# All units ahead of f's leaf products, every second copy on VectorE, y's rows in PSUM, the projection ahead of f's folds

**Trace summary.** The page is one execution under the profiler, slowest core; times in us unless marked ns, Lnnn a source line. Parts: engine busy times, 40 slices in busy tenths (PEclk is TensorE's granted clock), DMA queues, the critical chain, the costliest instruction groups (busy, mean ns, idle before and its releaser), DMA issues.

```text
span 154.8 us, 2559 instructions; the slowest of 8 cores (147.4 to 154.8 us)
## 1 busy us (share of the span) xinstructions
PE 126.6 (82%) x757; PEld 83.7 (54%) x759; DVE 98.7 (64%) x529; ACT 88.5 (57%) x228; POOL 58.3 (38%) x65
## 2 busy tenths in 40 slices
PE   5599679597957419999979999799887996668994
PEld 1046443443431217778657766568784553426993
DVE  1552144828727759778799999977827757963312
ACT  2524762431992642766689876875805793589100
POOL 7310360373814507558949386080000540005000
PEclk9999999857995555799999999999999999655699
DMA  3959999999999995399899958000000099920001
GB/s 88 254 120 249 243 291 353 329 329 339 329 332 365 331 350 201 64 294 243 277 273 342 287 205 290 0 4 0 2 0 0 13 290 272 425 126 4 0 0 34
DMA packets 8093, 30.76 MB, mean 199 GB/s; under 512 B 992, under 2 KB 4624, under 8 KB 5008
## 3 DMA queue, kind: packets, MB, share of 16 engines
q0 software_dynamic: 3456, 26.05, 51.1%
q1 hardware_dynamic: 3888, 4.24, 10.5%
q10 hardware_dynamic: 736, 0.31, 0.7%
HBM read 30.44 MB, written 0.16 MB: 198 GB/s over the span
## 4 chain that ended last, share of the span: by engine, by line
DVE 36%; PE 34%; ACT 15%; DMA 8%; issue 5%; SPq 1%; ACTq 0%; DVEq 0%
DVE g L361 14%; PE ps L801 7%; PE ps L917 7%; DVE ps L376 6%; DVE g L398 6%; DMA g<-in_w1b,idx 5%; PE ps L717 4%; ACT g L609 3%; ACT pT L590 3%; DMA tab_s<-in_table 3%; PE ps L768 2%; ACT leafT L542 2%; PE ps L677 2%; PE ps L760 2%; DVE g L436 2%
## 5 line engine op out<-in xcount | busy, mean ns | idle before, releaser
L578 ACT ACTIVATE pt<-ps,nmax 128x512 f32<-128x512 f32 x32 | 22.0, 686 | 26.3 <-DVE nmax L376 26.2
L361 DVE CUSTOM_DVE_ANT_0 g<-g,ps 128x128 f32<-128x128 f32 x160 | 35.0, 281 | 0.0
L246 POOL TENSOR_TENSOR g<-g,act_h 128x1280 f32<-128x1280 f32 (+1 forms) x11 | 23.2, 2109 | 15.3 <-ACT act_h L663 14.5
L768 PE MATMUL ps<-cst,pt 128*128 128x128 f32 x136 | 25.3, 315 | 1.0 <-ACT pt L578 1.0
L227 POOL DMA_INDIRECT g<-in_w1b,idx x12 | 12.7, 1057 | 35.2 <-DVE idx L340 33.2
L590 ACT ACTIVATE pT<-ps 128x512 f32<-128x512 f32 x32 | 19.0, 593 | 10.5 <-PE ps L768 10.4
L376 DVE CUSTOM_DVE_ANT_0 ps<-ps,strip 128x512 f32<-128x512 f32 x32 | 22.2, 694 | 3.7 <-PE ps L760 3.6
L760 PE MATMUL ps<-ks,qs 32*128 32x512 f32 x32 | 16.9, 532 | 8.5 <-ACT pt L578 8.4
L801 PE MATMUL ps<-cst,g 128*128 128x128 f32 x132 | 18.9, 297 | 5.5 <-DVE ks L345 5.5
L768 PEld LDWEIGHTS ps<-cst,pt 128*128 128x128 f32 x136 | 16.5, 156 | 11.3 <-issue 8.8
L609 ACT ACTIVATE g<-g,act_h 128x128 f32<-128x128 f32 x72 | 22.3, 397 | 0.2
(11 more groups left out here) (128 smaller groups left out, 152.8 us busy)
## 6 DMA issues: line engine op xcount, KB each, us to landing
strip<-bias_t SPq DMA_DIRECT2D x2, 1240.0 KB, 10.4
nodes<-in_nw SPq DMA_DIRECT2D x1, 384.0 KB, 5.7
wk_s<-in_wk SPq DMA_DIRECT2D x1, 256.0 KB, 4.3
wq_s<-in_wq SPq DMA_DIRECT2D x1, 256.0 KB, 4.8
g<-in_w1b,idx POOLq DMA_INDIRECT x12, 10.6
g<-in_w2b,idx POOLq DMA_INDIRECT x12, 12.2
cst<-in_cf SPq DMA_DIRECT2D x1, 130.0 KB, 4.1
cbt<-in_cb ACTq DMA_DIRECT2D x1, 128.5 KB, 4.3
```

The costliest lines, as they stand in the source:

```text
L246: G.tensor_tensor(w, w, act_h[:, n, first:first + count].unsqueeze(2).to_broadcast([P, count, P]), ALU.mult).then_inc(S["mul2"], 1)
L361: last = V.tensor_tensor_reduce(out=w[:, k, :], in0=w[:, k, :], in1=rows, scale=1.0, scalar=0.0, op0=ALU.mult, op1=ALU.add, accum_out=hid[ ...
L578: A.activation(pt[:, r % 2, :], bank(SB_[r % 2]), ACT.Exp, scale=-1.0, bias=nmax[:, r:r + 1], accum_out=den[:, qt, h:h + 1]).then_inc(S["e ...
L768: last = T.transpose(quarter(TB[r % 2], k), pt[:, r % 2, k * P:(k + 1) * P], ident)
```

**Starting point.**

- time, median of 3: 156.23 us (156.08 to 156.30)
- the profiled execution: 156.56 us, its slowest core's span 154.8 us
- spans of the 8 cores: 147.4 to 154.8 us
- busy share: TensorE, VectorE, ScalarE, GpSimd: 82%, 64%, 57%, 38%
- granted TensorE clock, last 12 of 40 slices, tenths of full speed: 9 9 9 9 9 9 6 5 5 6 9 9
- DMA, last 12 slices, tenths: 0 0 0 0 9 9 9 2 0 0 0 1

**Reference program.**

```python
xn = _layernorm(x)                       # x: (4, 512, 128), 4 batches
x = x + attn(xn) + ffn(xn)

def attn(x):                             # H = 16 heads of D = 8, 512 keys
    q, k, v = heads(x @ w_qkv.T)
    s = softmax(q @ k.T * D ** -0.5 + compute_bias(N, N, rel_bias_table))
    return (s @ v) @ w_proj.T + b_proj

def ffn(x):
    xn = (x - mean) / sqrt(std + 1e-5)
    q, k, v = fff(xn, "q"), fff(xn, "k"), fff(xn, "v")      # relu leaves
    y = xn + softmax(q @ k.T / sqrt(128)) @ v
    return y + fff(y, "f")                                   # gelu leaves

def fff(x, t):                           # tree of depth 8, 256 leaves of width 16
    node = 0
    for _ in range(8):
        node = 2 * node + 1 + (x . nw[node] + nb[node] > 0)
    leaf = node - 255
    h = act(x @ w1[leaf] + b1[leaf])     # every row has its own w1, w2: (128, 16), (16, 128)
    return h @ w2[leaf] + b2[leaf]
```

**Change tried.** In front of f's leaf products all units are now worked off, and one unit more than before is begun ahead of f's tree. Of the later rings (27, 29, 31, 33) VectorE makes the copy that ScalarE made. ScalarE copies y's two tiles to PSUM, and f's products read them there, one whole tile on each side of the norm. GpSimd scales ten units of f's first tile and none of the second; VectorE scales ten of the second and adds them in pairs; ScalarE scales six of each. The second attention's value matmuls of the first three key tiles come ahead of v's last fold. The norm, the transposes and the projection come ahead of f's folds, with idle matmuls (`keep_busy`) between them.

```diff
--- before.py
+++ after.py
@@ -53,6 +53,11 @@
     if r < SECOND_AT:
         return r
     return None if r < SECOND_AT + QT else r - QT
+
+
+def by_vector(r):
+
+    return r > LEAF_END + 2 and r % 2 == 1
 
 
 def ring_of(u):
@@ -159,19 +164,19 @@
 
         TAB_B, NBQ_B, XC_B, XN_B, XR_B, XN2_B, ROWS_B = 1, 3, 6, 2, 3, 1, 5
         WARM_B = 7
-        LOGIT = {"k": ((2, 0), (3, 0)), "v": ((6, 0), (7, 0)), "f": ((5, 0), (6, 0))}
-        PATH = {"q": ((4, 0), (4, NQ)), "k": ((7, 0), (4, 0)), "v": ((6, 0), (7, 0)), "f": ((7, 0), (6, 0))}
-        ID_B = {"q": 6, "k": 4, "v": 7, "f": 5}
+        LOGIT = {"k": ((2, 0), (3, 0)), "v": ((6, 0), (7, 0)), "f": ((6, 0), (7, 0))}
+        PATH = {"q": ((4, 0), (4, NQ)), "k": ((7, 0), (4, 0)), "v": ((6, 0), (7, 0)), "f": ((6, 0), (7, 0))}
+        ID_B = {"q": 6, "k": 4, "v": 7, "f": 6}
         KB, QB, VB = (7, 6, 6, 6), (0, 7), 3
         SB_, TB, OB = (0, 1), (2, 3), 4
         FB = {"q": 6, "k": 7, "v": 6}
         LAST_B = 7
-        YB, YTB, ATB, PRB, RB = (6, 5), 7, 5, 6, (7, 0)
+        YB, YTB, ATB, PRB, RB = (6, 5), 7, 2, 3, (7, 6)
 
         S = {n: ctx.enter_context(nc.semaphore(n)) for n in (
             "d_xa d_xb d_c d_cb d_t d_nq d_n d_nb d_far d_wk d_wq d_wv d_w d_b d_u d_u2 d_out tab_ps tab_sb filled rt_in rt_mid "
             "rt_out ln_c ln_d ln_r ln_xn ln_xn2 zeroed nbd_ok nbq_ps nbq_sb xc_ps xc_sb xnT_ps xnT_sb xn2T_ps xn2T_sb "
-            "rows_ok logit bit path leaf id_ps idx_sb k_ps q_ps v_ps k_high q_high k_split q_split v_sb sc mx ex tp tpc "
+            "rows_ok logit bit path leaf id_ps idx_sb k_ps q_ps v_ps k_high q_high k_split q_split v_sb sc mx ex tp tpc tpv yrow "
             "pv rmat o4_sb turned rden norm attT_ps attT_sb proj red biased biased_v hid_ok hid_last mul1 mul2 scaled joined fold f_fold "
             "kq_sb v2_sb v2_last o2 y_sb yT_ps yT_sb g_act fin dv pl").split()}
         G1 = [ctx.enter_context(nc.semaphore(f"g1_in{i}")) for i in range(BUFS)]
@@ -280,9 +285,8 @@
                 fetch_in(n)
             for n in range(EARLY_TILES, TILES):
                 fetch_out(n)
-            for i in range(QT):
-                pool.wait_ge(S["g_act"], i + 1)
-                products(EARLY_TILES + i, LW // 2, LW // 2 - ACT_UNITS)
+            pool.wait_ge(S["g_act"], 1)
+            products(EARLY_TILES, 0, POOL_UNITS)
 
         @block.vector
         def _(dve):
@@ -446,6 +450,7 @@
             g = g2[n % BUFS]
             V.tensor_tensor(g[:, 0:half], g[:, 0:half], g[:, half:2 * half], ALU.add).then_inc(S["joined"], 1)
             row_max(LEAF_END)
+            row_max(LEAF_END + 1)
             dve.wait_ge(S["ex"], SECOND_AT + QT)
             V.reciprocal(den2[:, 2, :], den2[:, 1, :]).then_inc(S["rden"], 1)
             dve.wait_ge(S["fold"], EARLY_TILES)
@@ -457,42 +462,47 @@
                                        ).then_inc(S["y_sb"], 1)
             dve.wait_ge(S["yT_ps"], 1)
             V.tensor_copy(yT[:], quarter(YTB, 0, QT)).then_inc(S["yT_sb"], 1)
-            row_max(LEAF_END + 1)
+            row_max(LEAF_END + 2)
             decide("f")
-            row_max(LEAF_END + 2)
+            row_max(LEAF_END + 3)
             numbers("f")
-            for s in range(LEAF_END + 3, RINGS):
-                slot(s)
-                if s == LEAF_END + 3:
+            for s in range(LEAF_END + 4, RINGS + 1):
+                if s < RINGS:
+                    slot(s)
+                if by_vector(s - 1):
+                    dve.wait_ge(S["tp"], s)
+                    u = unit_at(s - 1)
+                    dve.wait_ge(S["pv"], u // QT - 1)
+                    V.tensor_copy(pT[:, u // QT % 2, :, u % QT, :], bank(TB[(s - 1) % 2]).rearrange("p (k q) -> p k q", q=P)
+                                  ).then_inc(S["tpv"], 1)
+                if s == LEAF_END + 4:
                     dve.wait_ge(S["d_w"], 32)
                     dve.wait_ge(S["y_sb"], QT)
                     for i in range(QT):
                         then(V.tensor_tensor(acc[:, i], acc[:, i], bpb[:], ALU.add))
                         then(V.tensor_tensor(acc[:, i], acc[:, i], y[:, i], ALU.add))
-                if s >= RINGS - 4:
-                    i, part = divmod(s - (RINGS - 4), 2)
-                    leaf_in(EARLY_TILES + i, part * LW // 2, LW // 2, y[:, i, :])
-                    if part:
-                        add_b1(EARLY_TILES + i)
-
-            def first_products(i):
-                n = EARLY_TILES + i
-                dve.wait_ge(S["g_act"], i + 1)
-                dve.wait_ge(G2[n % BUFS], 16 * (n // BUFS + 1))
-                scale_units(n, 0, LW // 2).then_inc(S["mul1"], 1)
-
-            first_products(0)
+
             dve.wait_ge(S["ex"], RINGS)
             V.reciprocal(den[:], den[:]).then_inc(S["rden"], 1)
+            dve.wait_ge(S["yrow"], 1)
+            leaf_in(EARLY_TILES, 0, LW, quarter(ROWS_B, 0))
+            add_b1(EARLY_TILES)
             dve.wait_ge(S["turned"], NG)
             dve.wait_ge(S["rden"], 2)
             V.tensor_tensor(att[:].rearrange("p t (h d) -> p (t h) d", d=D),
                             quarter(OB, 2, QT).rearrange("p (a d) -> p a d", d=D),
                             den[:].rearrange("p t h -> p (t h)").unsqueeze(2).to_broadcast([P, QT * H, D]), ALU.mult
                             ).then_inc(S["norm"], 1)
-            first_products(1)
+            n = TILES - 1
+            leaf_in(n, 0, LW, quarter(ROWS_B, 1))
+            add_b1(n)
             dve.wait_ge(S["proj"], 1)
             then(V.tensor_tensor(acc[:, 0:QT], acc[:, 0:QT], quarter(PRB, 0, QT).rearrange("p (t c) -> p t c", c=P), ALU.add))
+            dve.wait_ge(S["g_act"], 2)
+            dve.wait_ge(G2[n % BUFS], 16 * (n // BUFS + 1))
+            then(scale_units(n, 0, LAST_PARTS))
+            g = g2[n % BUFS]
+            V.tensor_tensor(g[:, 0:half], g[:, 0:half], g[:, half:2 * half], ALU.add).then_inc(S["mul1"], 1)
             for i in range(QT):
                 dve.wait_ge(S["f_fold"], i + 1)
                 V.tensor_tensor(acc[:, i], acc[:, i], quarter(RB[i], 0), ALU.add).then_inc(S["fin"], 1)
@@ -579,6 +589,8 @@
                              accum_out=den[:, qt, h:h + 1]).then_inc(S["ex"], 1)
 
             def keys_first(r):
+                if by_vector(r):
+                    return
                 u = unit_at(r)
                 act.wait_ge(S["tp"], r + 1)
                 if u is None:
@@ -645,27 +657,31 @@
             for s in range(LEAF_END):
                 slot(s)
             keys_first(LEAF_END - 1)
-            scale(LAST_EARLY, LAST_PARTS)
             act.wait_ge(S["fold"], LAST_EARLY)
             A.activation(v2[:, 0:KT - 1, :], quarter(FB["v"], 0, KT - 1).rearrange("p (t c) -> p t c", c=P), ACT.Copy
                          ).then_inc(S["v2_sb"], 1)
+            scale(LAST_EARLY, LAST_PARTS)
             exps(LEAF_END)
+            exps(LEAF_END + 1)
             keys_first(LEAF_END)
-            exps(LEAF_END + 1)
+            act.wait_ge(S["y_sb"], QT)
+            A.activation(quarter(ROWS_B, 0, QT), y[:].rearrange("p t c -> p (t c)"), ACT.Copy).then_inc(S["yrow"], 1)
+            exps(LEAF_END + 2)
+            keys_first(LEAF_END + 1)
             leaves("f")
-            for s in range(LEAF_END + 2, RINGS + 1):
+            for s in range(LEAF_END + 3, RINGS + 1):
                 slot(s)
                 if s == RINGS - 1:
                     A.activation(warm[:, 0:1], cst[:, 0:1], ACT.Gelu)
+            group_out(NG - 1)
             for i in range(QT):
                 n = EARLY_TILES + i
                 act.wait_ge(S["biased_v"], i + 2)
                 A.activation(act_h[:, n, :], hid[:, n, :], ACT.Gelu).then_inc(S["g_act"], 1)
-                scale(n)
+                scale(n, POOL_UNITS)
                 if i == 0:
-                    group_out(NG - 1)
-            act.wait_ge(S["attT_ps"], 1)
-            A.activation(attT[:], quarter(ATB, 0, QT), ACT.Copy).then_inc(S["attT_sb"], 1)
+                    act.wait_ge(S["attT_ps"], 1)
+                    A.activation(attT[:], quarter(ATB, 0, QT), ACT.Copy).then_inc(S["attT_sb"], 1)
 
         @block.tensor
         def _(pe):
@@ -760,10 +776,19 @@
                 T.matmul(bank(SB_[r % 2]), qs[HR * j:HR * j + HR, g, qt * P:(qt + 1) * P], ks[HR * j:HR * j + HR, g, :],
                          start=True, stop=True).then_inc(S["sc"], 1)
 
+            def copied(r):
+
+                by_v = sum(by_vector(k) for k in range(r + 1))
+                return ("tpv", by_v) if by_vector(r) else ("tpc", r + 1 - by_v)
+
+            def wait_copied(r):
+                name, n_copies = copied(r)
+                pe.wait_ge(S[name], n_copies)
+
             def transposes(r):
                 pe.wait_ge(S["ex"], r + 1)
                 if r >= 2:
-                    pe.wait_ge(S["tpc"], r - 1)
+                    wait_copied(r - 2)
                 for k in range(KT):
```

(66 more changed lines are left out.)

**Effect.** Change in run time: +4.1%.

| | before | after |
|---|---|---|
| time, median of 5 | 156.26 us (156.08 to 157.02) | 162.65 us (162.34 to 162.96) |
| ratio after / before | | 1.0407, interval 1.0351 to 1.0463 |
| profiled execution; slowest core's span | 156.56; 154.8 us | 162.34; 159.8 us |
| spans of the 8 cores | 147.4 to 154.8 us | 149.6 to 159.8 us |

A forecast was written before the change was run, and what follows sets the result against it. It took TensorE to set the time at the end: at full clock the last addition ends about 150.0 us against 152.5, 2.5 less, halved for a likely low clock to 1.2 less: 155.0 us, range 152.4 to 157.4.

The forecast's parts named there:

- the one on the clock: TensorE's gap before the norm: a low clock about as likely as not, so the 2.5 us gain was halved to 1.2.
- TensorE's gap behind the units: TensorE's long gap from 133.5 to 138.2 us, while f's leaf products and the norm are done, forecast to risk a low clock.
- With the clock down on arrival: From the norm on: an idle row of eight matmuls costs 3.6 us, not 1.7; end at 153 or later, not 150.0.
- The strongest way to a slower end: Behind the norm: clock low through both idle rows and first folds, 3.5 us over the full-clock sum, about 157.2 us.
- the tail: From the norm at 138.2 us: transposes, projection, two idle rows, 29 folding blocks (6.9 us), ending about 150.0 at full clock.
- the units' pace: Units ahead of f's products: TensorE needs 3.12 us for two, so the last transposes end near 133 us.
- The y part: Two additions: 0.6 us for later last folds and two more second-value matmuls, 0.5 us for values and scores before the tree's path.

**Why the prediction was wrong.**

It said 155.0 us, 1.2 us less than before; 162.65 was measured, 6.4 us more than before and above its range. The main cause is TensorE's clock, which fell to half (1.2 of 2.4 GHz) while the attention's units ran, on two cores of the profile. In the kernel before, f's leaf products stood among the last units and set the end of that stage, so slower units cost next to nothing. With the products moved behind all the units, every microsecond of the units counts.

- **Main cause.** From the moment VectorE has f's leaf numbers to its first leaf product the changed kernel took 14.2 us on six cores and 18.8 on the two whose clock fell at 122 and 124 us; the time is that of the slowest core. With eight idle matmuls added between the units, which cost 0.6 us in this stretch, no clock fell there, numbers to end took 31.5 us in place of 35.4 on the slowest core, and the kernel took 158.57 us instead of 162.65. With the products moved behind the units in the kernel before, and nothing else changed, the time rose by 2.4 us to 158.67, and numbers to end took 35.2 and 35.3 us on the two cores whose clock fell in the units first, against 30.5 to 31.9 on the four that came through this stretch quickest, at full clock.
- **The step that failed** is the one on the clock: the prediction let it fall only in TensorE's gap behind the units ("With the clock down on arrival" at the norm), and priced half of that. It took the units themselves at full clock, as the slowest core of before had run them up to 132 us. The strongest way to a slower end, 157.2 us, was placed in the tail as well. Core 1 of before could have warned: its clock fell at 127 us, and it cost nothing against core 4 (32.04 and 32.05 us from numbers to end). From its first product to its end, and on core 4, whose clock fell at 132 (us, then busy us of TensorE, its weight loads, VectorE, ScalarE, GpSimd, then the granted clock, DMA share, GB/s):

```profile
core 1 of [0, 1, 2, 3, 4, 5, 6, 7], span 152.8 us
...
126.90:150.60 23.70, 22.12 (x131) 16.61 (x127) 12.84 (x79) 11.81 (x32) 2.26 (x2) 0.64 0.37 125
...
core 4 of [0, 1, 2, 3, 4, 5, 6, 7], span 154.8 us
...
128.80:152.50 23.70, 19.21 (x122) 14.85 (x122) 12.82 (x78) 10.94 (x29) 2.26 (x2) 0.71 0.34 124
```

- **Second cause: the units' pace.** The prediction took 3.12 us for two units, and so the first product 12.6 us behind the numbers (121.6 to 134.2): at full clock it was 14.2. The 3.12 was read in a kernel where ScalarE made all copies. VectorE's copy of each second unit stands ahead of the next unit's maximum and waits for transposes, so TensorE waits in turn. With ScalarE making all copies again it was 11.2 us, but ScalarE's load of the GELU table then came ahead of its last copy and put the norm 0.6 to 1.6 us further behind the first product. From numbers to end a core gained 0.3 to 0.9 us where its clock fell (0.5 on the slowest) and 2.3 where it never did. Outside the cores' spans 0.7 us more was gained, as in every execution of every kernel here in which VectorE makes none of the units' copies (1.8 to 1.9 us of the time lie outside, against 2.4 to 2.6); what it is spent on is not shown. The kernel took 160.81 us.
- **The y part: right in its sum.** 0.6 and 0.5 us were forecast; from v's relu to f's numbers 13.0 us was measured in place of 11.94. Undoing it gave 1.05 us back there but 1.5 were lost in the units, with one unit less begun ahead.
- **The tail: right at full clock, too dear at half.** Forecast at full clock from norm to last addition: 11.8 us (138.2 to 150.0); measured 11.6. In it the 29 folding blocks, forecast at 6.9 us, took 6.49, which is what the row named for them gives (58 matmuls at 2.01 us for eighteen). With the clock down on arrival, 3.6 us for each idle row and an end at 153 or later were forecast, 14.8 us or more behind the norm; measured 13.0 to 13.3, the first row 2.6 to 3.1 us and the second 1.73, as the clock came back during the first or just behind it. Without the two rows, the cores with a late fall were some 1.1 us faster from numbers to end.
- **The balance of the two profiled slowest cores.** Span 5.0 us more: 0.6 from a later arrival at v's relu, 1.06 from the y part, 3.36 from numbers to end (35.41 less 32.05); 0.8 more lies outside the spans. On a core with a late fall the last term is -1.4 (30.61 less 32.05): less those 4.8 us, the profiled execution of 162.34 would have taken about 157.5, an estimate. So without a fall in the units the prediction would still have missed 155.0. Even the -1.4 is a gain over the slowest core alone: on cores 0, 2 and 7 of before, with falls at 133 to 135 us, numbers to end took 30.7 to 30.8, as long as in the changed kernel, where the y part comes on top.
- **What stays open.** What makes the clock fall on one core and not on its neighbour, and why it fell 2 us behind the numbers in the changed kernel and 8 with the products moved alone. With the y part as before it fell in the units as well, on six cores of eight; with ScalarE's copies on two. That VectorE's pauses bring it about is not shown: with ScalarE copying it fell at 122.6 and 123.7 us all the same. And it is not certain to fall there: without the two rows of idle matmuls, where nothing was changed in the units, two of four runs took 155.3 and 155.7 us, the profiled one with no fall in the units, and two 160.8 and 161.8.

The Trainium skill, page "TensorE: Matmul & The Clock Gate", Part 1, says that "the default state is throttled, and activity releases the throttle", and that the moment of this release varies from run to run. Here the moment of the fall varied: one execution of the changed kernel had cores that fell at 122 and 124, at 133 to 140 us and never. On activity the trace differs from what that sentence suggests, and the measurement decides: on core 2 the clock stayed at half although the profile shows TensorE busy for 4.00 of 4 us three times over. The clock of that core, by 4 us (columns as above):

```profile
120.00:124.00 4.00, 3.29 (x23) 1.86 (x19) 2.40 (x9) 2.73 (x7) 1.13 (x2) 1.00 0.00 0
124.00:128.00 4.00, 4.00 (x19) 1.94 (x18) 2.29 (x6) 1.96 (x6) 2.80 (x3) 0.52 0.67 225
128.00:132.00 4.00, 4.00 (x20) 2.37 (x18) 0.89 (x4) 1.94 (x5) 0.00 (x0) 0.50 0.99 272
132.00:136.00 4.00, 4.00 (x18) 1.97 (x17) 2.01 (x5) 1.94 (x5) 0.00 (x0) 0.50 0.97 288
136.00:140.00 4.00, 3.68 (x19) 2.03 (x18) 1.35 (x3) 1.92 (x4) 0.00 (x0) 0.50 0.74 298
...
144.00:148.00 4.00, 3.13 (x9) 1.71 (x10) 3.96 (x37) 2.35 (x8) 2.33 (x1) 0.50 0.02 4
148.00:152.00 4.00, 4.00 (x27) 2.86 (x26) 2.90 (x6) 2.08 (x7) 0.00 (x0) 0.99 0.00 0
```

**What to carry to other kernels.**

Before moving TensorE's work out from under another engine's, price it at both clocks: the slowest of eight cores is the one whose clock fell in the worst place, and eight short idle matmuls were worth 4.1 us here. A pace read from a row holds only while the same engines do the same steps; a copy moved to the engine that also starts the next unit couples the two. And read all cores' stretches by one landmark: the page of one core hides that the cores are of several kinds.

**What the runs showed of the hardware.**

Once down at 124 us on core 2 of the changed kernel, the clock stayed at half through 16 us in which the profile shows TensorE busy for nearly all of the time (4.00 of 4 us three times over, then 3.68), and came back only at 148 us, near the end of the first row of eight idle matmuls behind the norm (2.77 us). With a single idle matmul after each of eight unit slots (0.38 us each in the profile) it stayed up through the units on all eight cores of the profile, and the slowest core's mean clock was 0.901 or 0.912 in four executions of four; without them it was 0.850 or 0.851 in five of five. VectorE's copy of 128x512 from PSUM took 0.69 us against ScalarE's 0.59, so little was lost in the copy itself; the 3 us between leaf numbers and first product (14.2 against 11.2) came from where the copy stood in VectorE's order of work.
